# Four neighbouring token rows per partition, and gates stored from where they are made, in a cross-attention and mixture-of-experts kernel

**Profile.** How to read it: one execution, slowest core, us unless ns; L and a number is a source line. 1 busy time by engine, 2 the same in 40 slices (tenths; PEclk the granted TensorE clock), 3 DMA queues, 4 the chain that set the end, 5 groups by cost and what they waited for, 6 DMA issues and landing times.

```text
span 157.9 us, 4065 instructions
## 1 busy us (share of the span) xinstructions
PE 143.5 (91%) x1209; PEld 134.5 (85%) x1209; DVE 103.3 (65%) x319; ACT 79.0 (50%) x222; POOL 80.9 (51%) x98
## 2 busy tenths in 40 slices
PE   5986996989999999897989999999997999999990
PEld 5875885779998999896868899999996999999990
DVE  0548599989899977897759875365453363484350
ACT  3179357857464694830544243544754544535031
POOL 3550003948553686214781577777777777535000
PEclk9999999999999999999999999999999999999999
DMA  4999995130000003028953089878437996810454
GB/s 128 328 315 290 248 144 92 34 126 11 2 2 4 0 0 110 27 69 268 286 142 109 17 241 367 274 265 222 154 80 226 328 335 209 268 50 21 132 150 133
DMA packets 23821, 24.50 MB, mean 155 GB/s; under 512 B 2525, under 2 KB 16713, under 8 KB 23801
## 3 DMA queue, kind: packets, MB, share of 16 engines
q1 hardware_dynamic: 20608, 20.57, 44.4%
q0 software_dynamic: 1440, 2.82, 6.4%
q10 hardware_dynamic: 1753, 0.87, 2.0%
HBM read 19.91 MB, written 4.33 MB: 154 GB/s over the span
## 4 chain that ended last, share of the span: by engine, by line
PE 72%; DVE 10%; ACT 8%; DMA 3%; issue 3%; SPq 0%; ACTq 0%; DVEq 0%
PE psum L1378 26%; PE psum L1391 14%; PE psum L1439 9%; PE psum L1421 5%; DMA early<-in_L_xattn_W_kv_dram 3%; PE psum L1154 2%; PE psum L1405 2%; PE psum L1156 2%; PE psum L1155 2%; DVE prob L849 2%; DVE negmax L844 2%; ACT g_room L643 2%; PE psum L1365 2%; PE psum L1288 1%; DVE perm L929 1%
## 5 line engine op out<-in xcount | busy, mean ns | idle before, releaser
L1378 PE MATMUL psum<-probT,w 128*128 128x128 f32 x368 | 45.5, 276 | 2.8 <-issue 1.7
L1378 PEld LDWEIGHTS psum<-probT,w 128*128 128x128 f32 x368 | 43.0, 192 | 3.8 <-issue 2.7
L1096 DVE SCALAR_TENSOR_TENSOR probT<-psum,bias_col,prob 128x128 f32<-128x128 f32 x92 | 26.0, 345 | 28.3 <-ACT prob L743 27.6
L743 ACT ACTIVATE prob<-psum,bias_col 128x128 f32<-128x128 f32 x92 | 26.2, 368 | 35.1 <-PE psum L1378 35.1
L573 POOL DMA_INDIRECT g_room<-xf_scratch,idx x22 | 22.1, 1003 | 15.9 <-issue 6.0
L530 POOL TENSOR_TENSOR prob<-prob,rowsum 128x1232 f32<-128x1232 f32 x8 | 18.0, 2250 | 22.5 <-DVE rowsum L840 22.5
L1391 PE MATMUL psum<-w,probT 128*128 x184 | 25.0, 279 | 0.3 <-DVE probT L1096 0.2
L1391 PEld LDWEIGHTS psum<-w,probT 128*128 128x128 f32 x184 | 22.6, 191 | 0.9 <-issue 0.8
L582 POOL DMA_INDIRECT y_scratch<-xnT,out_row x16 | 16.4, 1023 | 9.8 <-DVE xnT L1105 6.4
L1439 PE MATMUL psum<-vo,probT 128*128 128x128 f32 (+1 forms) x160 | 19.3, 276 | 0.0
L1439 PEld LDWEIGHTS psum<-vo,probT 128*128 128x128 f32 (+1 forms) x160 | 18.5, 192 | 0.0
(11 more groups left out here) (186 smaller groups left out, 203.2 us busy)
## 6 DMA issues: line engine op xcount, KB each, us to landing
w<-in_L_ffn_W_dram SPq DMA_DIRECT2D x54, 256.0 KB, 5.2
early<-in_L_xattn_W_kv_dram SPq DMA_DIRECT2D x2, 512.0 KB, 6.2
y_scratch<-zero_rows SPq DMA_DIRECT2D x2, 512.0 KB, 8.4
x_sb<-in_x_dram SPq DMA_DIRECT2D x2, 256.0 KB, 5.0
early<-in_L_xattn_W_q_dram SPq DMA_DIRECT2D x1, 512.0 KB, 6.1
early<-in_L_xattn_W_out_dram SPq DMA_DIRECT2D x1, 512.0 KB, 8.6
early<-in_L_ffn_b_dram SPq DMA_DIRECT2D x1, 512.0 KB, 3.8
xf_scratch<-xf SPq DMA_DIRECT2D x2, 256.0 KB, 2.6
```

The lines of the kernel that those rows point to most:

```text
L743: act.activation(silu[:, j % 2, c, :], psum[:, 2 * (j % 2), c * P:(c + 1) * P], ACT.Silu, bias=bias_col[:, 0, bass.ds(expert, 1), c]).then ...
L1096: dve.scalar_tensor_tensor(out=hT[:, j % 2, c, :], in0=psum[:, 2 * (j % 2) + 1, c * P:(c + 1) * P], scalar=bias_col[:, 1, bass.ds(expert[j ...
L1378: ins = pe.matmul(psum[:, 2 * (j % 2) + a, c * P:(c + 1) * P], w13[:, j % WR, a, c * P:(c + 1) * P], xt[:, j % XR, :], start=True, stop=True)
```

**Old kernel.**

| | us |
|---|---|
| median of 3 runs | 160.51 |
| lowest, highest | 160.01, 161.1 |
| the profiled execution's own time | 159.87 |
| its span, first to last instruction | 157.9 |
| TensorE busy | 143.5 (91%) |
| VectorE busy | 103.3 (65%) |
| GpSimd busy | 80.9 (51%) |
| ScalarE busy | 79.0 (50%) |

**Reference program.**

```python
def _L0_ffn_ref(x, Wg, bg, W1, b1, W3, b3, W2, b2):
    logits = x @ Wg + bg
    probs = jax.nn.softmax(logits, axis=-1)
    top_v, top_i = jax.lax.top_k(probs, TOP_K)
    top_v = top_v / (top_v.sum(axis=-1, keepdims=True) + 1e-06)
    onehot = jax.nn.one_hot(top_i, NUM_EXPERTS, dtype=x.dtype)
    combine = jnp.einsum('bsk,bske->bse', top_v, onehot)
    out = jnp.zeros_like(x)
    for e in range(NUM_EXPERTS):
        h = jax.nn.silu(x @ W1[e] + b1[e]) * (x @ W3[e] + b3[e])
        out = out + combine[..., e:e + 1] * (h @ W2[e] + b2[e])
    return out
x = x + _L0_xattn_ref(_layernorm(x, axis=-1), ctx_1024, ...)
x = x + _L0_ffn_ref(_layernorm(x, axis=-1), ...)
```

**Patch.** Token row `b * 512 + 4 * p + t` now stands in tile `b * 4 + t`, partition `p`. The four rows of a partition and a batch follow each other in memory (2 KB). All that numbers tokens follows: the loads of `x`, the stores to `xf_scratch` (2 KB runs for the first four tiles, 1 KB for each of the two pairs after), the loads of `y_back` and the stores of the output (2 KB runs), the zeroed rows, `row_of` and `iota_n`, the latter with a pattern of four dimensions. The two `y_scratch` stores of zeros (L417), the gathers and the scatters keep their form, with other rows in their lists.

The gates are no longer transposed: L1502, L1135 and the wait at L1503 go. SP waits for `gate_ok` (that `gate_w` is made) in the place where it waited for `gateT_ok`, and stores `gate_w` itself with four DMAs, each of 128 partitions x 4 floats: 128 runs of 16 bytes. Before it were two DMAs of 8 runs of 512 bytes.

```diff
--- before.py
+++ after.py
@@ -188,7 +188,6 @@
         zsum = sb("zsum", [P, T])
         den = sb("den", [P, T])
         gate_w = sb("gate_w", [P, K, T])
-        gateT = sb("gateT", [K * T, P])
         base_e = sb("base_e", [P, (T - FIRST) * E])
         row_f = sb("row_f", [P, DIRECT])
         second = sb("second", [P, DIRECT])
@@ -284,8 +283,6 @@
         iota_n_ok = sem("iota_n_ok")
         y_zero = sem("y_zero")
         gate_ok = sem("gate_ok")
-        gateT_mm = sem("gateT_mm")
-        gateT_ok = sem("gateT_ok")
         gate_st = sem("gate_st")
         slot_gate_ok = [sem(f"slot_gate_ok{n}") for n in range(DIRECT)]
         back_to_ok = sem("back_to_ok")
@@ -374,9 +371,13 @@
         def y_bank(t):
             return psum[:, Y_OWN[t], 0:P] if t in Y_OWN else stage_bank(("y", t))[:, 0:P]
 
-        out_rows = out.rearrange("b (t p) d -> p (b t) d", p=P)
+        out_rows = out.rearrange("b (p t) d -> p b t d", p=P)
+
+        def rows_of_half(dram, k, half):
+            row = k * (N + P) + half * BANK
+            return dram[row:row + BANK, :].rearrange("(p t) d -> p t d", p=P)
+
         OWN_AT = [psum[:, RANK_BANK, :], psum[:, 6, :]]
-        GATE_AT = psum[0:K * T, RANK_BANK, 0:P]
         AFTER = 4
         assert T == 8
 
@@ -390,11 +391,11 @@
 
         @block.sync
         def _(sp):
-            x_v = x.rearrange("b (t p) d -> p (b t) d", p=P)
-            sp.dma_start(x_sb[:, 0:TB, :], x_v[:, 0:TB, :]).then_inc(ld["x0"], 16)
+            x_v = x.rearrange("b (p t) d -> p b t d", p=P)
+            sp.dma_start(x_sb[:, 0:TB, :], x_v[:, 0, :, :]).then_inc(ld["x0"], 16)
             sp.dma_start(wkv_sb[:, 0:INNER], w_kv[:, 0:INNER]).then_inc(ld["wk"], 16)
             sp.dma_start(wq_sb, w_q[:, :]).then_inc(ld["wq"], 16)
-            sp.dma_start(x_sb[:, TB:T, :], x_v[:, TB:T, :]).then_inc(ld["x1"], 16)
+            sp.dma_start(x_sb[:, TB:T, :], x_v[:, 1, :, :]).then_inc(ld["x1"], 16)
             sp.dma_start(wkv_sb[:, INNER:2 * INNER], w_kv[:, INNER:2 * INNER]).then_inc(ld["wv"], 16)
             sp.dma_start(wout_sb, w_out.rearrange("(c p) d -> p c d", p=P)).then_inc(ld["wout"], 16)
             sp.dma_start(wg_sb[:, :], w_g[:, :]).then_inc(ld["router"], 16)
@@ -408,8 +409,7 @@
             sp.dma_start(xf_dram[PAD_ROW:PAD_ROW + P, :], zero_rows[:, :]).then_inc(xf_st[0], 16)
             for k in range(K):
                 for t in groups[2]:
-                    row = k * (N + P) + t * P
-                    sp.dma_start(xf_dram[row:row + P, :], zero_rows[:, :]).then_inc(zero_st, 16)
+                    sp.dma_start(rows_of_half(xf_dram, k, t // TB)[:, t % TB, :], zero_rows[:, :]).then_inc(zero_st, 16)
 
             sp.dma_start(gate_dram[PAD_ROW:PAD_ROW + P, :], zero_rows[:, 0:1]).then_inc(gate_st, 16)
             for k in range(K):
@@ -439,29 +439,26 @@
                 if n == 2:
                     sp.wait_ge(zero_st, 16 * K * len(g))
                 for k in range(K):
-                    row = k * (N + P) + g.start * P
-                    sp.dma_start(xf_dram[row:row + len(g) * P, :].rearrange("(t p) d -> p t d", p=P),
+                    sp.dma_start(rows_of_half(xf_dram, k, g.start // TB)[:, g.start % TB:g.start % TB + len(g), :],
                                  xf[:, g.start:g.stop, :]).then_inc(xf_st[n // 2], 16)
 
             for j in range(WR, NT):
                 if j == FULL:
                     sp.wait_ge(eid_ok, 1)
                 elif j == 2 * FULL + 4:
-                    sp.wait_ge(gateT_ok, 1)
+                    sp.wait_ge(gate_ok, 1)
                     for k in range(K):
-                        row = k * (N + P)
-                        sp.dma_start(gate_dram[row:row + N, :].rearrange("(t p) o -> t (p o)", p=P),
-                                     gateT[k * T:(k + 1) * T, :]).then_inc(gate_st, 16)
+                        for half in range(B):
+                            sp.dma_start(rows_of_half(gate_dram, k, half).rearrange("p t o -> p (t o)"),
+                                         gate_w[:, k, half * TB:(half + 1) * TB]).then_inc(gate_st, 16)
                 expert_weights(j)
 
             for n in range(YR):
                 sp.wait_ge(y_st[n], 16 * len(range(n, NT - DIRECT, YR)))
             for k in range(K):
-                row = k * (N + P)
-                sp.dma_start(y_back[:, k, 0:TB, :],
-                             y_dram[row:row + BANK, :].rearrange("(t p) d -> p t d", p=P)).then_inc(back[0][k], 16)
+                sp.dma_start(y_back[:, k, 0:TB, :], rows_of_half(y_dram, k, 0)).then_inc(back[0][k], 16)
             sp.wait_ge(o_ok, 1)
-            sp.dma_start(out_rows[:, 0:TB, :], xn[:, 0:TB, :]).then_inc(stored, 16)
+            sp.dma_start(out_rows[:, 0, :, :], xn[:, 0:TB, :]).then_inc(stored, 16)
             sp.wait_ge(stored, 16 * B)
 
         @block.gpsimd
@@ -497,7 +494,8 @@
                           allow_small_or_imprecise_dtypes=True).then_inc(const_ok, 1)
                 pool.iota(row_base[:, :], pattern=[[0, 1]], base=PAD_ROW, channel_multiplier=1,
                           allow_small_or_imprecise_dtypes=True).then_inc(const_ok, 1)
-                pool.iota(row_of[:, :, :], pattern=[[P, T], [N + P, K]], base=-PAD_ROW, channel_multiplier=1,
+                pool.iota(row_of[:, :, :].rearrange("p (b t) k -> p b t k", b=B), pattern=[[BANK, B], [1, TB], [N + P, K]],
+                          base=-PAD_ROW, channel_multiplier=TB,
                           allow_small_or_imprecise_dtypes=True).then_inc(const_ok, 1)
 
             def rstd_step(n):
@@ -541,7 +539,8 @@
                                        ALU.subtract).then_inc(xn_ok[2], 1)
                 elif t == 2:
                     pool.wait_ge(st_free, slot[("vo", len(vo_groups) - 1)] + 1)
-                    pool.iota(iota_n, pattern=[[1, N]], base=0, channel_multiplier=0,
+                    pool.iota(iota_n.rearrange("p (b t q) -> p b t q", b=B, t=TB), pattern=[[BANK, B], [1, TB], [TB, P]],
+                              base=0, channel_multiplier=0,
                               allow_small_or_imprecise_dtypes=True).then_inc(iota_n_ok, 1)
             for n in range(TWICE + 1, TWICE + G - 1):
                 rstd_step(n)
@@ -592,7 +591,7 @@
 
             def gather_gates():
 
-                pool.wait_ge(gate_st, 16 * (1 + K))
+                pool.wait_ge(gate_st, 16 * (1 + K * B))
                 for n in range(DIRECT):
                     j = NT - DIRECT + n
                     pool.indirect_dma_start(slot_gate[:, n:n + 1], None, gate_dram[:, :],
@@ -768,9 +767,7 @@
             for n in range(YR):
                 act.wait_ge(y_st[n], 16 * len(range(n, NT - DIRECT, YR)))
             for k in range(K):
-                row = k * (N + P) + BANK
-                act.dma_start(y_back[:, k, TB:T, :],
-                              y_dram[row:row + BANK, :].rearrange("(t p) d -> p t d", p=P)).then_inc(back[1][k], 16)
+                act.dma_start(y_back[:, k, TB:T, :], rows_of_half(y_dram, k, 1)).then_inc(back[1][k], 16)
             act.wait_ge(gate_ok, 1)
             act.wait_ge(back[0][0], 16)
             for t in range(TB):
@@ -778,7 +775,7 @@
             act.wait_ge(own_mm, 2)
             act.activation(xn[:, TB:T, :], OWN_AT[1].rearrange("p (t d) -> p t d", d=P), ACT.Copy).then_inc(o_ok_2, 1)
             act.wait_ge(o_ok_2, 1)
-            act.dma_start(out_rows[:, TB:T, :], xn[:, TB:T, :]).then_inc(stored, 16)
+            act.dma_start(out_rows[:, 1, :, :], xn[:, TB:T, :]).then_inc(stored, 16)
 
         @block.vector
         def _(dve):
@@ -1130,9 +1127,6 @@
                     direct_tokens()
                 elif j == FULL + 3:
                     gates()
-                elif j == FULL + 6:
-                    dve.wait_ge(gateT_mm, 1)
-                    dve.tensor_copy(gateT[:, :], GATE_AT).then_inc(gateT_ok, 1)
                 elif NT - AFTER <= j < NT - AFTER + DIRECT:
                     back_to_tokens(j - NT + AFTER)
 
@@ -1497,10 +1491,6 @@
                 if j + 2 < NT:
                     expert_xT(j + 2)
                 down(j - 1)
-                if j == FULL + 5:
-                    pe.wait_ge(gate_ok, 1)
-                    pe.transpose(GATE_AT, gate_w[:, :, :].rearrange("p k t -> p (k t)"), ident[:, :]).then_inc(gateT_mm, 1)
-            pe.wait_ge(gateT_ok, 1)
             pe.wait_ge(xt_ok, NT)
             for t in range(TB, T):
                 pe.matmul(own_at(t), ident[:, :], x2[:, t, :], start=(t == TB), stop=False, skip_group_check=True)
```

**Forecast.** TensorE, busy 91% of the span, was taken to bound the kernel. Hole 1.38, transpose 0.11, end 0.65 and start 0.1 summed to 2.24 us, off 160.51: 158.3 us, range 157.4 to 159.6.

**After the run.** Change in run time: -1.6%.

| | before | after |
|---|---|---|
| median | 160.34 us (4 runs, 160.01 to 161.1) | 157.87 us (4 runs, 156.83 to 158.51) |
| ratio to before | | 0.9835, 95% interval 0.9801 to 0.9869 |
| the profiled execution | 159.87 | 156.83 |
| its span | 157.9 | 155.1 |

The kernel became 1.65% faster. 158.3 us had been forecast. The medians are 2.47 us apart, the two profiled executions 2.8.

The account below looks back on a forecast made before the run.

Parts of the forecast that it names:

- The hole: Expert loop, TensorE ahead of `up(14)`: SP's wait for `gateT` delays tile 14's weights; removing it gains 1.38 us.
- The account of the weights behind it: SP's queue: four gate stores take 1.7 us, tile 14's weights issued at 112.2, landed at 116.6; margin 3.5 us.
- The transpose: Expert loop, TensorE: without L1502 its beat falls from 2.90 to 2.79 us, a gain of 0.11 us.
- The end: Output stores: 2 KB runs gain 0.3 us, SP's store starting sooner 0.35; together 0.65 us, bounds 0.1 and 1.0.
- of 0.48 I take 0.35: Output end: SP's store starts at most 0.48 us earlier, counting in full only while engines are otherwise idle; 0.35 taken.
- The start: Load of `x` ahead of the key weights gets faster by 0.24 us; 0.1 passes on, bounds 0 and 0.24.
- GpSimd and the gates by slot: Gathers and scatters keep up with TensorE 1.5 us earlier; second gate gather lands after 3.7 us, at 137.0, covered.
- A: Loads and stores: run length brings nothing, only 1.49 us from hole and transpose go, 159.0 us; chance 0.22.
- B: SP's queue: small stores delay tile 14's weights, some or all of the hole stays; with all, 159.6 us; chance 0.10.
- C: Ahead of `up(14)`: gate stores make weights land after 122.4, 5.8 us later than reckoned, slower at 162.1 us; chance 0.04.
- The packets: Profile page: some 5,100 runs of 512 bytes become 1,280 of 2 KB; count under 2 KB falls by about 5,000.
- faster by over 1%: Whole kernel: measured time below 158.9 us, given chance 0.68; within 1% 0.28, slower 0.04.

Follow-up runs that it names:

- both runs that keep the transpose: Kernel before with gate stores moved from ahead of tile 14's weights to tile 17's, ratio 0.9878; kernel after with the gates' old transposed way, ratio 0.9919.
- the other profile with the old end: Kernel before with SP's wait and gate stores moved from ahead of tile 14's weights to tile 17's: median 158.43 us, ratio 0.9878, span 156.6.
- the two other profiles with short runs of `y_back`: Kernel before with gate stores moved to ahead of tile 17's weights, ratio 0.9878; kernel after with `y_back` loads in 512-byte runs again, span end 155.5 us.
- the run with 12 such stores: Kernel after with 8 more stores of 128 runs of 16 bytes behind the four gate stores on SP's queue: span 160.4 us, one execution.
- the late wait: Kernel after with SP also waiting, ahead of its four gate stores, for VectorE's round for tile 10: ratio 1.0012, span 158.3 us.

**Why the prediction was right, step by step.**

- **The hole** (1.38 us forecast): 1.38. Moving the wait in the kernel before takes it away, moving it back brings it. The account of the weights behind it was too cheap where it took the small stores, and the margin hid that: they took the engines some 2.0 to 3.0 us (4 x 0.50 to 4 x 0.74), near or beyond the upper end of 2.8 that was set, at 60 to 90 ns a run where 29 was the first guess. SP was at them for 1.84 us (1.7 forecast), and the weights were issued at 111.87 (112.2 forecast). The landing comes out at some 117.0, where 116.6 was forecast, and the margin at 2.8 us instead of 3.5.
- **The transpose** (0.11): 0.11, beat against beat, and 2.90 stays in both runs that keep the transpose.
- **The end** (0.65, bounds 0.1 and 1.0): 1.00 between the two profiles, at the upper bound, and 0.74 against the other profile with the old end. Run length was 0.41, not 0.3. The head start was 0.59 or 0.33, where 0.35 was taken. The weak step is "of 0.48 I take 0.35": before SP's store goes out the engines are idle (a share of 0.00 from 152 to 154.5 us in the kernel before), so the condition that the prediction itself names for counting in full was met, and what it starts sooner comes off the end. The head start grew by 0.54 between the two profiles: L1144 began 0.48 us after TensorE's L1513 before, and L1138 0.06 ahead of it (L1503) now. But the 0.48 were long for that wait, 0.22 in the two other profiles with short runs of `y_back`. That 0.35 lies close to 0.33 is luck: a discount that wasn't due, on a wait that was longer than in those.
- **The start** (0.1): not shown. `x` does land some 0.2 us sooner, but the key weights behind it vary by more than a us.
- **GpSimd and the gates by slot**: covered, as forecast. The gather of gates took 4.4 us to landing instead of 3.7, and L1043 began at 136.95, right behind VectorE's own work. `iota_n` took 1.05 us instead of 0.99, behind which the next wait was there as before.
- **The rivals**: A fell with 363 against 292 GB/s, and with it the rule of the Trainium skill in "DMA: Bandwidth & Descriptors", section Specifications, that 512 bytes already give line rate: in this kernel they gave 292 of the 363. The same section's warning on runs below 512 bytes, which spoke for B and C, is borne out in that such runs are dear (60 to 90 ns for 16 bytes, 29 for 512); that the engine reads, modifies and writes is shown by no run here. B was 2.8 us away. In the run with 12 such stores it did happen.
- **The packets**: those under 2 KB fell from 16,713 to 11,625, the 5,000 forecast. The chance given to "faster by over 1%" was 0.68; the interval lies wholly there.
- **The sum**: 2.24 us were forecast, off a median of 160.51. Measured are 2.47 between the medians (160.34 and 157.87). The hole and the transpose came as reckoned, with 1.49; the rest of the fit is an end that gained more than the 0.65, against a start for which nothing is shown.

Open: which of the two old ends is the usual one, what makes the key weights land anywhere between 6.2 and 7.6 us, and whether runs of 2 KB have a part in it.

**What to carry to other kernels.**

A hole in the busiest engine's row may come from an order within a DMA queue: count which weights are missing, look at what stands ahead of them in the queue, and ask whether it needs to wait there at all; moving one number did here what half of the change did. When two transfers share the engines at the end, any time that the first starts sooner while the engines are idle counts in full. A run of 16 bytes cost two to three times one of 512 here, so count small runs and not their bytes, put them where the queue has time to spare, and work that time out to the landing of what is behind them.

**What the runs showed of the hardware.**

A store run of 16 bytes held a DMA engine for some 60 to 90 ns (an estimate from the runs with 4 and with 12 such stores), two to three times a 512-byte run, at a DMA share of 0.70 that moved 47 GB/s. Runs of 2 KB stored at 363 GB/s where runs of 512 bytes gave 292. After the hole of 3.08 us TensorE's granted clock fell to 0.50 (1.2 GHz) in the window from 125 to 127 us above, and the `up` took 2.62 us. After the hole of 2.70 us in the profiled execution with the late wait the clock stayed at 1.00 and the `up` took 2.02: a longer hole can cost more than its length. Nor do the other executions say that 2.70 us are safe: of the ten executions with the late wait five show a mean clock of 1.0 at spans of 158.1 to 159.1 us, and five one of 0.979 to 0.990 at 159.8 to 163.2. The run with 12 stores, whose clock did fall, shows 0.989. Whether the hole is the reason in those five isn't shown, for they have no trace.
